# Token statistics from a column of the turning product and squares on ScalarE, and scaled masks on ScalarE

## The chip, the cores and the metric

The kernel runs on one core of a Trainium2 chip. The metric is the device time of one execution in microseconds; three runs of the kernel before gave 329.45, 329.61 and 334.69, with a median of 329.61 us.

## What the reference computes

An input of 8 images, 256 channels and 16x16 pixels goes through two residual blocks.

First block: a layer norm over channels; then, for groups of 8 channels, a gate `g = x * sigmoid(rows) * sigmoid(columns)`, its group norm, a 3x3 depthwise convolution with a pointwise one behind it, and a frequency feature (the magnitude of a 2-D Fourier transform, averaged and resized). The pixel weights are

```
wts = sum_c s1[c] * x2[c] + sum_c s2[c] * x1[c]     # x1: normed gate, x2: convolution; s1, s2: softmaxes
z   = gx * sigmoid(wts + freq_feat)
x   = x + z
```

Second block: each of the 2048 pixels is a token of 256 channels, `t`. It is layer-normed over its channels, `(t - mean) / sqrt(var + 1e-5)`; a router of 8 logits picks the best 2 of 8 experts; each expert is a 256-1024-256 MLP with gelu; the weighted sum is added to `t`.

## The kernel before

The work is in stages, and each engine's instruction list is written out by hand; semaphores order the engines. Up to about 56 us (times are from the start of the profiled span) x is loaded, normed, turned and transformed. The **map stage** follows, from 56 to 90 us: a loop over the 8 images that makes the pixel weights, z, the turned z, the tokens t and the router's logits. Then the router picks experts, the table of tokens by expert is built (to 106 us), and 39 tiles of up to 128 tokens pass through the experts (from 112 us to the end), while POOL gathers rows and adds results to the output by indirect DMAs.

In the map stage, for image u (two channel halves, t = 2u and 2u+1):

- TensorE runs `rest(u)`: the convolution's spread (L787), two products of a mask scaled by a coefficient, `coefw`, with the gate (L791), the frequency term (L794). Then it runs `back(u-2)` (L826): z of image u-2 times a `turner` (an identity beside the 8 router columns), which gives z turned to token order, 128 columns, with the router's share of z in 8 more columns. The convolution's taps for image 7, `taps(7)` (L778), stand between `rest(2)` and `back(0)`; all others come before the loop. `taps(7)` waits until ScalarE has done `shift(5)`, as it writes the bank that `shift(5)` reads.
- ScalarE runs `sigmoids(u)` (L653), for u = 0, 1, 4, 5 a `shift` (three copies out of a bank of taps, L626), and from u = 6 on `rows(u-6)` (L660, L661): the router's sigmoids and the scaled token rows `xn`. The other `rows` follow the loop.
- VectorE runs `apply_gate` (L1222, z = x * sigmoid), `weigh` (L1210, the scaled masks of image u+2, four buffers), then for image u-2 `z_logits` (L1232), `add_x` (L1237, the token t = x + z) and `stats_t` (L1243 and L1246: mean and variance of the 256 channels of each token, two blocks of 128 tokens). After the loop it runs `z_logits(7)`, the top-2 selection (L1270 to L1280, twelve short operations one behind the other), `add_x(7)`, `stats_t(7)`, and then the table (L1298 to L1356).
- POOL makes the frequency term's input `rf` (L519) and, five images behind, `scales` (L482 to L488): -mean and the power -1/2 of the variance.
- `back(b)` waits for `add_x(b-2)`, as the two share banks, and for the z of its own image.

SP issues transfers in order: the tokens of images 0 to 6 (`out`, L436, behind each `add_x`), the rows `xn` of images 0 to 6 (`rows_out`, L432, each behind its `rows` on ScalarE), the tokens of image 7, then, behind the expert order `perm` from VectorE, two quarters of the first expert's weights (L408), `rows_out(7)`, two more quarters, and eight biases (L425, L427). ScalarE splits each quarter into a high part (`split_hi`, L571) and VectorE into a low part (L989); after four of them ScalarE copies the first turned tile (`turned_hi(0)`, L669), VectorE makes its low part (L1391) and TensorE begins the experts (L918). POOL's first gather (L541) waits for the table (L1356) and for all `out` and `xn` transfers.

Of the kernel before, what the change touches and what calls it, by code (L numbers as in the profile page):

```python
# [27 lines left out]
ALU = mybir.AluOpType  # L28
ACT = mybir.ActivationFunctionType
AX_X = mybir.AxisListType.X  # L30
F32 = mybir.dt.float32
# [5 lines left out]
P = 128  # L37
# [41 lines left out]
NBIAS = 4  # L79
SCALES_BEHIND = 5  # L80
MULTIPLES = 1.5 * P * 2 ** 23
EARLY_GATES = 10
GATES_AT_ONCE = 3
DVE_GATES = 13
# [26 lines left out]
def build(nc, x_tok, const, const16, params, w1, w2, b2, out):  # L111
    with ExitStack() as ctx:
        def sb(name, shape, dt=F32):
            return ctx.enter_context(nc.sbuf_tensor(name, shape, dt))

        def sem(name):
            return ctx.enter_context(nc.semaphore(name))
# [47 lines left out]
        def place(n, at, size):  # L165

            return wt[:, n * EXPERT + at:n * EXPERT + at + size]

        turner = place(1, 0, 2 * HALVES * (P + E)).bitcast(F32).rearrange("p (a n) -> p a n", a=HALVES)
        wgc = turner.rearrange("p a n -> p (a n)")[:, P:P + 2 * E].rearrange("p (a e) -> p a e", a=HALVES)  # L170
        behind_xn = 2 * NBLK * XC - EXPERT
        hot = place(3, behind_xn, 2 * NBLK * P).rearrange("p (r q) -> p r q", q=2 * NBLK)
        wide = behind_xn + 2 * NBLK * P
# [41 lines left out]
        bterm = sb("bterm", [P, NT])  # L215
        bias = sb("bias", [P, NT])
        fm = sb("fm", [P, NT, H])
        tmv = sb("tmv", [P, NBLK, 2])
        trs64 = sb("trs64", [P, NBLK])
        minus_half = sb("minus_half", [P, NBLK])  # L220
        lg = sb("lg", [P, NBLK, E])
# [55 lines left out]
        dev_c = sem("dev_c")  # L277
        var_g = sem("var_g")
        dev_g = sem("dev_g")
        var_t = sem("var_t")  # L280
        tr_done = sem("tr_done")
        tr_copied = sem("tr_copied")
        padded = sem("padded")
# [178 lines left out]
        def _(pool):  # L462
# [8 lines left out]
            g = nc.gpsimd  # L471
            pool.wait_ge(cst_in, 16)
            for a in range(HALVES):
                turned_ident = turner[:, a, a * E:a * E + P]
                ins = g.tensor_copy(turned_ident, cc("ident"))
            ins.then_inc(turner_set, 1)
            pool.wait_ge(pad_zero, 1)
            def scales(b):

                at = slice(2 * b, 2 * b + 2)  # L480
                pool.wait_ge(var_t, b + 1)
                g.tensor_scalar(shift64[:, at], tmv[:, at, 0], -1.0, None, ALU.mult)  # L482
                g.tensor_scalar(trs64[:, at], tmv[:, at, 1], EPS_G, 1.0 / XS ** 2, ALU.add, ALU.mult).then_inc(pool_step, 1)
                pool.wait_ge(pool_step, 2 * b + 1)
                g.tensor_tensor(out=trs64[:, at], in0=trs64[:, at], in1=minus_half[:, at], op=ALU.pow)\
                    .then_inc(pool_step, 1)
                pool.wait_ge(pool_step, 2 * b + 2)
                g.tensor_tensor(out=shift64[:, at], in0=shift64[:, at], in1=trs64[:, at], op=ALU.mult).then_inc(trs_done, 1)  # L488

            for b in range(POOL_PADS):  # L490
                pool.wait_ge(tr_copied, b + 1)
# [75 lines left out]
        def _(act):  # L567
# [48 lines left out]
            def shift(u):  # L616

                if u == 0:
                    act.wait_ge(pad_zero, 2)
                act.wait_ge(taps_mm, TAP_ORDER.index(u) + 1)  # L620
                if u >= 4:
                    act.wait_ge(map_done, u - 3 if u < 6 else u - 1)
                for r in range(TAPS):
                    q = slice(32 * r, 32 * r + 32)
                    src, dst, n = max(r - 1, 0), max(1 - r, 0), H - abs(r - 1)
                    a = nc.scalar.activation(  # L626
                        shifted[slot_of(u)][q, :].rearrange("p (t h w) -> p t h w", t=2, w=W)[:, :, dst:dst + n, :],
                        ps[q, TAP_BANK[u], :].rearrange("p (t h w) -> p t h w", t=2, w=W)[:, :, src:src + n, :],
                        ACT.Copy)
                a.then_inc(shift_done, 1)  # L630
# [14 lines left out]
            def sigmoids(u):  # L645

                act.wait_ge(map_done, u + 1)
                for t in (2 * u, 2 * u + 1):
                    if t == 0:
                        act.wait_ge(coef_done, 5)  # L650
                    if t >= 2:
                        act.wait_ge(z_done, t - 1)
                    nc.scalar.activation(sig[:, t % 2, :], ps[:, WB[u % 2], (t % 2) * PX:(t % 2 + 1) * PX],  # L653
                                         ACT.Sigmoid, bias=bias[:, t:t + 1]).then_inc(sig_done, 1)

            def rows(b):

                act.wait_ge(trs_done, b + 1)
                for k in (2 * b, 2 * b + 1):
                    nc.scalar.activation(xn[:, k, C:XC], lg[:, k, :], ACT.Sigmoid, scale=trs64[:, k:k + 1])  # L660
                    nc.scalar.activation(xn[:, k, 0:C], xt[:, k, :], ACT.Identity, bias=shift64[:, k:k + 1],  # L661
                                         scale=trs64[:, k:k + 1]).then_inc(xn_done, 1)
# [7 lines left out]

            for u in range(B):
                sigmoids(u)
                if u in (0, 1, 4, 5):
                    shift(u + 4 if u < 2 else u + 2)
                if u > SCALES_BEHIND:
                    rows(u - SCALES_BEHIND - 1)
            for b in range(B - SCALES_BEHIND - 1, B):
                rows(b)
            nc.scalar.activation(warm[:, :], eps_c, ACT.Gelu_apprx_tanh)
            for h in range(QUARTERS_FIRST):  # L680
# [22 lines left out]
        def _(pe):  # L703
# [79 lines left out]
            def rest(u):  # L783
                if u >= 2:
                    pe.wait_ge(sig_done, 2 * u - 2)
                pe.wait_ge(shift_done, u + 1)
                pe.matmul(ps[:, WB[u % 2], :], cst[0:96, CONST["spread"]], shifted[slot_of(u)][0:96, :],  # L787
                          start=True, stop=False)
                for t in (2 * u, 2 * u + 1):
                    pe.wait_ge(coef_done, t + 1 if t < 4 else t + 2)  # L790
                    pe.matmul(ps[:, WB[u % 2], (t % 2) * PX:(t % 2 + 1) * PX], coefw[:, t % 4, :], gated[:, t, :],  # L791
                              start=False, stop=False)
                pe.wait_ge(rf_done, 2 * u + 2)
                pe.matmul(ps[:, WB[u % 2], :], wfpd[:, :], rf[:, u % 2, :], start=False, stop=True)\  # L794
                    .then_inc(map_done, 1)
# [18 lines left out]
            def back(b):  # L814

                if b == 0:
                    pe.wait_ge(turner_set, 1)
                    pe.wait_ge(gate_sig, 2)
                if b == 1:
                    pe.wait_ge(shift_done, 5)  # L820
                if b >= 2:
                    pe.wait_ge(t_done, b - 1)
                pe.wait_ge(z_done, 2 * b + 2)
                for k in range(2):
                    for a in range(HALVES):
                        m = pe.matmul(ps[:, BACK[b % 2] + k, a * P:(a + 1) * P + E],  # L826
                                      z[:, 2 * b + a, k * P:(k + 1) * P], turner[:, a, :], start=(a == 0),
                                      stop=(a == HALVES - 1), skip_group_check=True)
                m.then_inc(zt_done, 1)
# [146 lines left out]
        def _(dve):  # L976
# [228 lines left out]
            v.tensor_scalar(bterm[:, :], bterm[:, :], pcol[:, 15:16], None, ALU.add).then_inc(small_ready, 1)  # L1205
            def weigh(t):

                if t >= 4:
                    dve.wait_ge(map_done, t // 2 - 1)
                v.tensor_scalar(coefw[:, t % 4, :], cc("blocks"), coef[:, t:t + 1], None, ALU.mult).then_inc(coef_done, 1)  # L1210

            dve.wait_ge(dve_step, steps[0])
# [11 lines left out]

            def turned(b):

                return ps[:, BACK[b % 2]:BACK[b % 2] + 2, 0:HALVES * (P + E)].rearrange("p k (a n) -> p k a n", a=HALVES)[:, :, :, 0:P]

            def z_logits(b):

                dve.wait_ge(zt_done, b + 1)
                return v.tensor_tensor(out=lg[:, 2 * b:2 * b + 2, :], in0=ps[:, BACK[b % 2]:BACK[b % 2] + 2, P:P + E],  # L1232
                                       in1=xlg[:, 2 * b:2 * b + 2, :], op=ALU.add)

# [1 line left out]
                t = xt[:, 2 * b:2 * b + 2, :].rearrange("p k (a n) -> p k a n", a=HALVES)  # L1236
                v.tensor_tensor(out=t, in0=turned(b), in1=t, op=ALU.add).then_inc(t_done, 1)  # L1237

            def stats_t(b):

                dve.wait_ge(t_done, b + 1)
                for k in (2 * b, 2 * b + 1):
                    ins = v.bn_stats(bn6[:, k, :], xt[:, k, :])  # L1243
                link(ins)
                for k in (2 * b, 2 * b + 1):
                    ins = v.bn_aggr(tmv[:, k, :], bn6[:, k, :])  # L1246
                ins.then_inc(var_t, 1)

            for b in range(B + 2):
                if b < B:  # L1250
                    apply_gate(2 * b)
                    apply_gate(2 * b + 1)
                if b < 2:
                    field(b + 2)
                if b + 2 < B:
                    weigh(2 * b + 4)
                    weigh(2 * b + 5)
                if 2 <= b <= B:
                    z_logits(b - 2)
                    add_x(b - 2)  # L1260
                    stats_t(b - 2)


            link(z_logits(B - 1))
# [14 lines left out]
                    dve.wait_ge(logit_done, 1)  # L1279
            v.tensor_tensor(out=sel16[:, :, :], in0=pick[:, 0], in1=pick[:, 1], op=ALU.add).then_inc(sel_done, 1)  # L1280
            add_x(B - 1)
            stats_t(B - 1)
            dve.wait_ge(prefix_mm, 1)


# [230 lines left out]
```

## Time and profile before

| what | value |
|---|---|
| median of three runs | 329.61 us (329.45 to 334.69) |
| span of the profiled execution, first to last instruction | 328.0 us |
| TensorE busy / VectorE / ScalarE / POOL | 92% / 75% / 56% / 50% of the span |
| mean granted TensorE clock | 0.966 of full |
| indirect gathers, 39 | 1309 ns each on POOL (mean) |

The page lists no time of the profiled execution other than its span; the runs are timed from outside, and the two lower ones lie 1.5 and 1.6 us above that span. The shares of busy time are averages over all stages; for the map stage the timeline of each engine is read, and "idle before" in it says what ended a wait.

### The profile page before, as it was taken

What the parts mean: (1) busy time and instruction counts of PE and PEld (TensorE: products, weight loads), DVE (VectorE), ACT (ScalarE), POOL (GpSimd) and SP (SyncE); (2) the same over time, 40 slices, a digit from 0 to 9 for tenths busy, and PEclk for the clock granted to TensorE, in tenths of its full rate; (3) what the DMA queues carried; (4) which work ended last, traced back from release to release, by engine and by line L of the source; (5) the groups of instructions that cost most, each with busy time, mean ns of one, the idle gap of its engine ahead of it and who ended that gap; (6) DMA issues with size and microseconds to landing.
All of it is one profiled execution on the core that took longest, in us unless ns stands there. A gap on an engine that the chain in (4) does not pass through costs nothing.

```text
span 328.0 us, 8710 instructions
## 1 busy us (share of the span) xinstructions
PE 302.8 (92%) x3018; PEld 228.6 (70%) x3018; DVE 246.7 (75%) x669; ACT 182.4 (56%) x522; POOL 163.7 (50%) x165
## 2 busy tenths in 40 slices
PE   7999999999614889999999999999999999999992
PEld 7778634567513387888888888888888888877761
DVE  4998978669898599788888989897865656565541
ACT  4556486616865275666667676767444444445430
POOL 6324922437520625664347575657664545436343
PEclk9999999999955799999999999999999999999998
DMA  7500000002379576878777877884364343424321
GB/s 210 193 3 1 0 2 1 0 32 90 106 262 313 109 247 204 219 194 201 199 191 183 220 188 201 201 222 83 70 99 85 64 83 59 74 58 60 63 34 12
DMA packets 36362, 39.63 MB, mean 121 GB/s; under 512 B 8448, under 2 KB 32992, under 8 KB 36320
## 3 DMA queue, kind: packets, MB, share of 16 engines
q1 hardware_dynamic: 29344, 29.63, 30.3%
q0 software_dynamic: 6976, 9.46, 17.0%
q8 instruction: 25, 0.41, 0.5%
q14 instruction: 17, 0.14, 0.1%
HBM read 29.89 MB, written 9.18 MB: 119 GB/s over the span
## 4 chain that ended last, share of the span: by engine, by line
PE 72%; DMA 11%; DVE 11%; issue 2%; POOLq 1%; ACT 1%; POOL 0%
PE ps L933 16%; DMA out<-xt,idx 9%; PE ps L918 8%; PE ps L922 8%; PE ps L920 8%; PE ps L934 8%; PE ps L778 7%; PE ps L759 3%; PE ps L872 2%; PE ps L787 2%; PE ps L791 2%; PE ps L794 2%; DMA fb<-xn_rows,idx 2%; PE ps L731 1%; PE ps L826 1%
## 5 line engine op out<-in xcount | busy, mean ns | idle before, releaser
L696 ACT ACTIVATE fb<-ps,b1t 128x128 f32<-128x128 f32 (+7 forms) x312 | 82.0, 376 | 83.0 <-issue 80.7
L933 PE MATMUL ps<-wt,fb 128*128 x312 | 117.0, 379 | 0.0
L918 PE MATMUL ps<-fb,wt 128*128 128x128 f16 (+7 forms) x624 | 114.3, 214 | 2.4 <-DVE fb L1391 2.4
L922 PE MATMUL ps<-fb,wt 128*128 128x128 f16 (+7 forms) x624 | 114.3, 214 | 0.0
L920 PE MATMUL ps<-fb,wt 128*128 128x128 f16 (+7 forms) x624 | 114.2, 214 | 0.0
L553 POOL DMA_INDIRECT out<-xt,idx x39 | 66.7, 1711 | 82.8 <-DMA out<-xt,idx 39.6
L934 PE MATMUL ps<-wt,fb 128*128 x312 | 85.0, 272 | 0.0
L918 PEld LDWEIGHTS ps<-fb,wt 128*128 x624 | 61.0, 98 | 32.6 <-issue 2.8
L541 POOL DMA_INDIRECT fb<-xn_rows,idx x39 | 51.0, 1309 | 28.5 <-issue 11.3
L920 PEld LDWEIGHTS ps<-fb,wt 128*128 x624 | 60.4, 98 | 3.3
L922 PEld LDWEIGHTS ps<-fb,wt 128*128 x624 | 60.4, 98 | 0.0
L1409 DVE TENSOR_SCALAR fb<-fb 128x1024 f16<-128x1024 f32 (+7 forms) x39 | 25.8, 661 | 26.7 <-ACT fb L696 26.7
L1411 DVE SCALAR_TENSOR_TENSOR fb<-fb 128x1024 f16<-128x1024 f32 (+7 forms) x39 | 44.1, 1130 | 1.3
L989 DVE SCALAR_TENSOR_TENSOR wt<-wt 128x1024 f16<-128x1024 f32 x32 | 38.2, 1216 | 0.0
L571 ACT ACTIVATE wt<-wt 128x1024 f16<-128x1024 f32 x32 | 34.3, 1107 | 4.0 <-DMA wt<-w 4.0
L1423 DVE SCALAR_TENSOR_TENSOR xt<-b2t,ps 128x256 f32<-128x256 f32 (+7 forms) x39 | 16.3, 418 | 22.9 <-PE ps L934 22.4
L933 PEld LDWEIGHTS ps<-wt,fb 128*128 128x128 f16 x312 | 30.5, 98 | 2.7
L934 PEld LDWEIGHTS ps<-wt,fb 128*128 128x128 f16 x312 | 30.5, 98 | 0.3
L778 PE MATMUL ps<-wt,fb 128*96 128x512 f32 x48 | 21.8, 599 | 0.0
L519 POOL TENSOR_TENSOR fb<-cst,fm 128x256 f32<-128x256 f32 x16 | 10.7, 689 | 21.9 <-PE ps L794 12.9
L669 ACT ACTIVATE fb<-ps 128x256 f16<-128x256 f32 (+7 forms) x39 | 16.1, 414 | 8.1 <-PE ps L872 8.1
L1426 DVE CUSTOM_DVE_ANT_0 xt<-ps,xt,gates 128x256 f32<-128x256 f32 (+7 forms) x39 | 18.8, 483 | 1.4
(208 smaller groups left out, 402.9 us busy)
## 6 DMA issues: line engine op xcount, KB each, us to landing
wt<-w SPq DMA_DIRECT2D x32, 512.0 KB, 3.9
b2t<-b SPq DMA_DIRECT2D x39, 128.0 KB, 3.5
xn_rows<-wt SPq DMA_DIRECT2D x8, 264.0 KB, 3.3
out<-xt SPq DMA_DIRECT2D x8, 256.0 KB, 2.1
xt<-x_tok SPq DMA_DIRECT2D x4, 256.0 KB, 4.5
xt<-x_tok SPq DMA_DIRECT2D x2, 512.0 KB, 7.6
b1t<-params SPq DMA_DIRECT2D x39, 4.0 KB, 2.6
fb<-xn_rows,idx POOLq DMA_INDIRECT x39, 3.8
```

The lines of the kernel that those rows point to most:

```text
L541: nc.gpsimd.indirect_dma_start(out=xg[0:ROWS[i], g, :], out_offset=None, in_=xn_rows, in_offset=bass.IndirectOffsetOnAxis(ap=idx[0:ROWS[i] ...
L553: nc.gpsimd.indirect_dma_start(out=out, out_offset=bass.IndirectOffsetOnAxis(ap=idx[0:ROWS[i], i:i + 1].bitcast(U32), axis=0), in_=yb[0:RO ...
L571: nc.scalar.activation(quarter(h, 0), staged(h), ACT.Copy, scale=WS).then_inc(hi_done, 1)
L696: a = nc.scalar.activation(hid[:, s, f * P:f * P + ROWS[n]], h_ps(s)[:, f * P:f * P + ROWS[n]], ACT.Gelu_apprx_tanh, bias=b1t[:, n % NBIAS ...
L778: m = pe.matmul(ps[0:96, TAP_BANK[u], :], tapw[:, k, :], xln_pad[:, 2 * u:2 * u + 2, 1:1 + H, k:k + W], start=(k == 0), stop=(k == TAPS - 1))
L918: pe.matmul(dst, hi, xT[:, s, c * P:c * P + rows], start=(c == 0 and f % 4 == 0), stop=False, skip_group_check=True)
L920: pe.matmul(dst, hi, xT[:, s, (2 + c) * P:(2 + c) * P + rows], start=False, stop=False, skip_group_check=True)
L922: m = pe.matmul(dst, lo, xT[:, s, c * P:c * P + rows], start=False, stop=(c == DC - 1), skip_group_check=True)
L933: pe.matmul(y_ps(s), hhi[:, s, f * P:(f + 1) * P], w, start=(f == 0), stop=False)
L934: m = pe.matmul(y_ps(s)[:, 0:C], hlo[:, s, f * P:(f + 1) * P], hi, start=False, stop=(f == FC - 1))
L989: v.scalar_tensor_tensor(out=quarter(h, 1), in0=staged(h), scalar=WS, in1=quarter(h, 0), op0=ALU.mult, op1=ALU.subtract).then_inc(lo_done, 1)
L1411: v.scalar_tensor_tensor(out=lo, in0=full_h, scalar=HS, in1=hi, op0=ALU.mult, op1=ALU.subtract)\
```

## The change

Three things move in the map stage.

1. The `turner` gets a 137th column of 1/256 beside the eight router columns, so `back(b)` also gives the mean of z over channels. VectorE forms -mean(t) from it and the mean of x, which is there already (`minus_mean`, in `z_logits`).
2. `stats_t` is dropped from VectorE. ScalarE's new `deviations_t(b)` sums the squares of t - mean with two instructions of 128x256 with an accumulated output, and POOL's `scales` works from that sum (one instruction of its four goes). `deviations_t(u-3)` stands in the loop from u = 3 on; those of images 5, 6 and 7 stand between the `rows` behind the loop.
3. `weigh(t)` for t = 4 to 15 goes from VectorE to ScalarE, right behind `sigmoids(u)`: `weigh(2u+4)` and `weigh(2u+5)`, ahead of `shift`.

```diff
-        turner = place(1, 0, 2 * HALVES * (P + E))...
+        turner = place(1, 0, 2 * HALVES * (P + EM))...          # EM = E + 1
+        wgm = turner...[:, P:P + 2 * EM].rearrange("p (a e) -> p a e", a=HALVES)
+        wgc = wgm[:, :, 0:E]
 # POOL
+            nc.gpsimd.memset(wgm[:, :, E:EM], 1.0 / C).then_inc(turner_set, 1)
             def scales(b):
                 pool.wait_ge(var_t, b + 1)
-                g.tensor_scalar(shift64[:, at], tmv[:, at, 0], -1.0, None, ALU.mult)
-                g.tensor_scalar(trs64[:, at], tmv[:, at, 1], EPS_G, 1.0 / XS ** 2, ALU.add, ALU.mult).then_inc(pool_step, 1)
+                g.tensor_scalar(trs64[:, at], ssq[:, at], 1.0 / (C * XS ** 2), EPS_G / XS ** 2, ALU.mult, ALU.add)\
+                    .then_inc(pool_step, 1)
...
-                g.tensor_tensor(out=shift64[:, at], in0=shift64[:, at], in1=trs64[:, at], op=ALU.mult).then_inc(trs_done, 1)
+                g.tensor_tensor(out=shift64[:, at], in0=minus_mean[:, at], in1=trs64[:, at], op=ALU.mult).then_inc(trs_done, 1)
 # ScalarE
+            def weigh(t):
+                act.wait_ge(map_done, t // 2 - 1)
+                nc.scalar.activation(coefw[:, t % 4, :], cc("blocks"), ACT.Copy, scale=coef[:, t:t + 1])\
+                    .then_inc(weighed, 1)
+            def deviations_t(b):
+                act.wait_ge(t_done, b + 1)
+                act.wait_ge(mean_t, b + 1)
+                for k in (2 * b, 2 * b + 1):
+                    a = nc.scalar.activation(squares[:, k, :], xt[:, k, :], ACT.Square, bias=minus_mean[:, k:k + 1],
+                                             accum_out=ssq[:, k:k + 1])
+                a.then_inc(var_t, 1)
             for u in range(B):
                 sigmoids(u)
+                if 2 * u + 4 < NT:
+                    weigh(2 * u + 4)
+                    weigh(2 * u + 5)
                 if u in (0, 1, 4, 5):
                     shift(u + 4 if u < 2 else u + 2)
+                if u >= 3:
+                    deviations_t(u - 3)
                 if u > SCALES_BEHIND:
                     rows(u - SCALES_BEHIND - 1)
-            for b in range(B - SCALES_BEHIND - 1, B):
+            deviations_t(B - 3)
+            rows(2)
+            deviations_t(B - 2)
+            rows(3)
+            rows(4)
+            deviations_t(B - 1)
+            for b in range(5, B):
                 rows(b)
 # TensorE, rest(u)
-                    pe.wait_ge(coef_done, t + 1 if t < 4 else t + 2)
+                    if t < 4:
+                        pe.wait_ge(coef_done, t + 1)
+                    else:
+                        pe.wait_ge(weighed, t - 3)
 # TensorE, back(b): 128 + EM columns in place of 128 + E
 # VectorE
             def z_logits(b):
                 dve.wait_ge(zt_done, b + 1)
+                v.scalar_tensor_tensor(out=minus_mean[:, 2 * b:2 * b + 2], in0=ps[...P + E:P + EM]...,
+                                       scalar=-1.0, in1=mv[:, 2 * b:2 * b + 2, 0],
+                                       op0=ALU.mult, op1=ALU.subtract).then_inc(mean_t, 1)
-            def stats_t(b):
-                dve.wait_ge(t_done, b + 1)
-                for k in (2 * b, 2 * b + 1):
-                    ins = v.bn_stats(bn6[:, k, :], xt[:, k, :])
-                link(ins)
-                for k in (2 * b, 2 * b + 1):
-                    ins = v.bn_aggr(tmv[:, k, :], bn6[:, k, :])
-                ins.then_inc(var_t, 1)
             for b in range(B + 2):
...
-                if b + 2 < B:
-                    weigh(2 * b + 4)
-                    weigh(2 * b + 5)
                 if 2 <= b <= B:
                     z_logits(b - 2)
                     add_x(b - 2)
-                    stats_t(b - 2)
...
             add_x(B - 1)
-            stats_t(B - 1)
             dve.wait_ge(prefix_mm, 1)
```

## Rows read from the trace of the kernel before

**Rows 1.** Busy time by stretch: us, busy us of each engine (instructions), clock, DMA share, GB/s.
```profile
71.00:78.00 7.00, 7.00 (x34) 4.87 (x34) 6.51 (x20) 3.24 (x8) 5.70 (x13) 1.00 0.12 41
107.00:113.00 6.00, 5.20 (x16) 1.77 (x13) 2.77 (x4) 1.41 (x2) 5.08 (x4) 0.68 0.59 119
```

**Rows 2.** Chain of waits, map stage to first gather: start us, us, what.
```profile
64.34 2.77 PE ps L778 x6
...
86.09 0.61 DVE xt L1237
...
89.58 0.30 DVE best L1270
...
95.11 0.19 DVE fb L1298
...
106.57 5.38 DMA fb<-xn_rows,idx
```

**Rows 3.** ScalarE's timeline, images 0 and 1: start us, us, line, operation, [idle before].
```profile
59.22 0.84 ACT L653 ACTIVATE fb<-ps,bias 128x256 f32<-128x256 f32 x2 [4.35 <-PE ps L794]
59.95 1.72 ACT L626 ACTIVATE fb<-ps 32x480 f32<-32x480 f32 x3
61.80 0.84 ACT L653 ACTIVATE fb<-ps,bias 128x256 f32<-128x256 f32 x2
62.53 1.72 ACT L626 ACTIVATE fb<-ps 32x480 f32<-32x480 f32 x3
```

**Rows 4.** The same timeline: eight instructions of 128x128 in the expert stage.
```profile
116.65 2.18 ACT L696 ACTIVATE fb<-ps,b1t 128x128 f32<-128x128 f32 x8 [1.69 <-PE ps L922]
```

**Rows 5.** ScalarE's timeline, images 4 to 7 and the rows behind.
```profile
77.69 0.84 ACT L653 ACTIVATE fb<-ps,bias 128x256 f32<-128x256 f32 x2 [1.06 <-PE ps L794]
...
81.20 0.84 ACT L653 ACTIVATE fb<-ps,bias 128x256 f32<-128x256 f32 x2 [1.06 <-PE ps L794]
81.93 0.30 ACT L660 ACTIVATE wt<-lg,trs 128x8 f32<-128x8 f32 x1
82.12 0.59 ACT L661 ACTIVATE wt<-xt,shift,trs 128x256 f32<-128x256 f32 x1
82.61 0.29 ACT L660 ACTIVATE wt<-lg,trs 128x8 f32<-128x8 f32 x1
...
84.71 0.84 ACT L653 ACTIVATE fb<-ps,bias 128x256 f32<-128x256 f32 x2 [1.31 <-PE ps L794]
...
97.66 0.58 ACT L661 ACTIVATE wt<-xt,shift,trs 128x256 f32<-128x256 f32 x1
```

**Rows 6.** The same timeline: an early sigmoid with its table load, and a square.
```profile
28.10 1.28 ACT L582 ACT_TABLE_LOAD   x1
...
30.85 0.43 ACT L614 ACTIVATE fb<-ps 128x288 f32<-128x288 f32 x1
```

**Rows 7.** The same timeline: a 128x1 instruction, the fourth quarter, the first turned tile.
```profile
54.66 0.20 ACT L643 ACTIVATE warm<-eps 128x1 f32<-128x1 f32 x1
...
106.97 1.06 ACT L571 ACTIVATE wt<-wt 128x1024 f16<-128x1024 f32 x1 [0.33 <-DMA wt<-w]
112.47 0.38 ACT L669 ACTIVATE fb<-ps 128x256 f16<-128x256 f32 x1 [4.44 <-PE ps L872]
```

**Rows 8.** SP's timeline behind the map stage: start us, us, line, transfer.
```profile
94.16 0.50 SPq L436 DMA_DIRECT2D out<-xt  x1
97.40 0.95 SPq L408 DMA_DIRECT2D wt<-w  x2
98.40 0.42 SPq L432 DMA_DIRECT2D xn_rows<-wt  x1
```

**Rows 9.** TensorE's and VectorE's timelines: turned z, its logits, the experts' counts.
```profile
66.96 1.09 PE L826 MATMUL ps<-wt 128*128 128x136 f32 x8
...
93.64 1.13 PE L849 MATMUL ps<-sel,c 128*128 128x128 f16 x16
...
68.08 0.17 DVE L1232 TENSOR_TENSOR lg<-ps,xlg 128x16 f32<-128x16 f32 x1 [1.54 <-PE ps L826]
```

More of the change, by code:

```diff
@@ L81 @@
 MULTIPLES = 1.5 * P * 2 ** 23
+EM = E + 1
 EARLY_GATES = 10
@@ L167, in place @@
             return wt[:, n * EXPERT + at:n * EXPERT + at + size]
-        turner = place(1, 0, 2 * HALVES * (P + E)).bitcast(F32).rearrange("p (a n) -> p a n", a=HALVES)
-        wgc = turner.rearrange("p a n -> p (a n)")[:, P:P + 2 * E].rearrange("p (a e) -> p a e", a=HALVES)
+        turner = place(1, 0, 2 * HALVES * (P + EM)).bitcast(F32).rearrange("p (a n) -> p a n", a=HALVES)
+        wgm = turner.rearrange("p a n -> p (a n)")[:, P:P + 2 * EM].rearrange("p (a e) -> p a e", a=HALVES)
+        wgc = wgm[:, :, 0:E]
+        squares = place(0, 0, 2 * NBLK * C).bitcast(F32).rearrange("p (k c) -> p k c", c=C)
         behind_xn = 2 * NBLK * XC - EXPERT
@@ L217, in build @@
         fm = sb("fm", [P, NT, H])
-        tmv = sb("tmv", [P, NBLK, 2])
+        minus_mean = sb("minus_mean", [P, NBLK])
+        ssq = sb("ssq", [P, NBLK])
         trs64 = sb("trs64", [P, NBLK])
@@ L279, in build @@
         dev_g = sem("dev_g")
+        mean_t = sem("mean_t")
         var_t = sem("var_t")
+        weighed = sem("weighed")
         tr_done = sem("tr_done")
@@ L473, in _ @@
             for a in range(HALVES):
-                turned_ident = turner[:, a, a * E:a * E + P]
-                ins = g.tensor_copy(turned_ident, cc("ident"))
-            ins.then_inc(turner_set, 1)
+                turned_ident = turner[:, a, a * EM:a * EM + P]
+                g.tensor_copy(turned_ident, cc("ident"))
+            nc.gpsimd.memset(wgm[:, :, E:EM], 1.0 / C).then_inc(turner_set, 1)
             pool.wait_ge(pad_zero, 1)
@@ L825, in back @@
                     for a in range(HALVES):
-                        m = pe.matmul(ps[:, BACK[b % 2] + k, a * P:(a + 1) * P + E],
+                        m = pe.matmul(ps[:, BACK[b % 2] + k, a * P:(a + 1) * P + EM],
                                       z[:, 2 * b + a, k * P:(k + 1) * P], turner[:, a, :], start=(a == 0),
@@ L1206, in weigh @@
             def weigh(t):
-                if t >= 4:
-                    dve.wait_ge(map_done, t // 2 - 1)
                 v.tensor_scalar(coefw[:, t % 4, :], cc("blocks"), coef[:, t:t + 1], None, ALU.mult).then_inc(coef_done, 1)
@@ L1225, in turned @@
             def turned(b):
-                return ps[:, BACK[b % 2]:BACK[b % 2] + 2, 0:HALVES * (P + E)].rearrange("p k (a n) -> p k a n", a=HALVES)[:, :, :, 0:P]
+                two = ps[:, BACK[b % 2]:BACK[b % 2] + 2, 0:HALVES * (P + EM)]
+                return two.rearrange("p k (a n) -> p k a n", a=HALVES)[:, :, :, 0:P]
             def z_logits(b):
                 dve.wait_ge(zt_done, b + 1)
+                v.scalar_tensor_tensor(out=minus_mean[:, 2 * b:2 * b + 2],
+                                       in0=ps[:, BACK[b % 2]:BACK[b % 2] + 2, P + E:P + EM].rearrange("p k e -> p (k e)"),
+                                       scalar=-1.0, in1=mv[:, 2 * b:2 * b + 2, 0],
+                                       op0=ALU.mult, op1=ALU.subtract).then_inc(mean_t, 1)
                 return v.tensor_tensor(out=lg[:, 2 * b:2 * b + 2, :], in0=ps[:, BACK[b % 2]:BACK[b % 2] + 2, P:P + E],
```

## The prediction

> **What bounds the kernel now.** First the busy time by stretch. In the map stage TensorE is busy 7.00 of 7 us while VectorE has 6.51 and ScalarE 3.24 [rows 1]: TensorE sets the pace of 3.5 us an image, VectorE is nearly full but behind it, and ScalarE seems to have half its time free. So work taken from VectorE in the loop buys nothing there. Then the chain of waits, to see where another engine takes over [rows 2]. It stays on TensorE through `taps(7)` at 64.34 until the sigmoids of image 7 at 84.71 [rows 5]. From there it is VectorE's: `add_x(5)` at 86.09, two images of `stats_t` and `add_x` before the last logits, top-2 from 89.58, the table from 95.11, and the first gather at 106.57, which lands 5.38 us later. Last ScalarE's timeline at both ends of the loop, since its free half lies unevenly: in images 0 and 1 it runs with no gap (59.22, 59.95, 61.80, 62.53) [rows 3], and ahead of the sigmoids of images 5, 6 and 7 it idles only 1.06, 1.06 and 1.31 us [rows 5].
>
> The span here is 328.0 us; the runs have a median of 329.61, so 1.6 us lie around it. I add a change in the chain to 329.6. Behind the gather all is a chain (tiles on TensorE, the last additions to the output), so a later first tile moves the end by as much.
>
> **Prices.** A scaled mask on ScalarE is 128x128. Eight instructions of that shape take 2.18 us [rows 4], 0.27 each, the lower bound. Upper bound: the row sigmoid and token row, 8 and 256 columns, run 0.19 and 0.49 from start to start [rows 5], so 0.34 at 128. I take 0.28, near the row of the same shape; a pair is 0.56 (0.54 to 0.68).
> One image of squares is two instructions of 128x256, each with its accumulator read out. The sigmoid of that shape gives a lower bound: 0.73 us from the first of a pair to the next work [rows 3], so 0.37 each and nothing for the read. Upper bound: the token row's 0.59 in full and another small instruction of 0.20 [rows 5, 7], 0.79 each. No row shows a read on ScalarE; I put a small instruction, 0.20, on a main one of 0.40. A pair is 1.2 (0.74 to 1.58).
> The Trainium skill ("ScalarE: Activation LUTs", section "What ACT_TABLE_LOAD costs") has 280 ns plus 0.833 ns a column for an instruction with a pointer operand, overlapping the next by 93. By that alone a square would be 0.40 and the masks 0.29, a pair of squares 0.8, and the sum below 330.4 in place of 331.5.
>
> **Masks ahead of the shifts: +1.1 us.** `weigh(4)` to `weigh(7)` go in front of `shift(4)` and `shift(5)`, in the stretch where ScalarE has no gap. `shift(5)` ends at 62.53 + 1.72 = 64.25 [rows 3] and `taps(7)` starts at 64.30 in TensorE's timeline, or 64.34 in the chain [rows 2]: there is 0.05 of cover. Four masks are 4 x 0.28 = 1.12, so `taps(7)`, and behind it in TensorE's queue `back(0)`, `rest(3)` and every later image, start 1.1 us later (1.0 to 1.3). VectorE, which is thereby freed, was not what TensorE waited for. Later masks and `shift(6)`, `shift(7)` are needed more than a microsecond after they are made, so they cost TensorE nothing.
>
> **ScalarE behind, images 4 to 7: +1.3 us.** The idle times before the sigmoids of images 5, 6 and 7 add up to 3.43 us, and they move along with TensorE. Into them go a pair of masks and a pair of squares in image 4, again in image 5, and a pair of squares in image 6: 2 x 0.56 + 3 x 1.2 = 4.7. The excess of 1.3 (0 to 2.7) reaches the sigmoids of image 7, where nothing covers it: z of image 7, `back(7)` and the logits hang on them. Image 3 has its own gap before it and is left out.
> What is queued behind the new wait on POOL: `scales(b)` now waits for ScalarE's sum, and `rf(7)` stands behind `scales(1)`; it is needed at the end of `rest(7)`, some 2 us after it can be made. One POOL instruction less an image is off the path too.
>
> **VectorE's tail: -1.25 us, and -0.25.** From 84.71 to the top-2 at 89.58 are 4.87 us. Without statistics: `add_x(5)` ends at 86.09 + 0.61 = 86.70; one small operation of at most 0.17 [rows 9] ahead of it makes it 86.87; `back(7)`, which waits for it, gives its logits 68.08 - 66.96 = 1.12 later as image 0 did [rows 9], and `add_x(6)` fits beneath it; mean and logits are 2 x 0.17. That is 88.33, 1.25 sooner. What is late next is `back(7)`, no longer VectorE. The last `stats_t(7)` lies beside the experts' counts on TensorE, which end at 93.64 + 1.13 = 94.77 [rows 9], so of the time up to 95.11 some 0.25 goes.
> The 137th column is 1/136 of 8 x 0.93 us, 0.05 in all, and is left out; so is POOL's small fill, long before its use.
>
> The table is thus 1.1 + 1.3 - 1.25 - 0.25 = 0.9 us later (-0.5 to +2.5).
>
> **Transfers behind ScalarE: +1.0 us.** After the sigmoids of image 7 ScalarE has four pairs of squares and seven images of rows at 2 x 0.68 = 1.37 [rows 5]. The rows of image 6 ended at 84.71 + 0.73 + 6 x 1.37 = 93.7; now at 84.71 + 2.4 + 0.73 + 4 x 1.2 + 8.2 = 100.8. SP's queue is in order: behind `rows_out(6)` come the tokens of image 7 (94.16 before), the first two quarters (97.40), `rows_out(7)` (98.40) [rows 8] and two quarters more. They go to about 101.3, 101.9, 102.9 and 103.5, 4.5 us later. The fourth quarter was copied by 106.97 + 1.06 = 108.0 and the first turned tile began on ScalarE at 112.47 [rows 7], behind it in its queue, so 4.4 us covered it; the table's 0.9 is added to that cover, so the quarters alone just fit. But the first gather, from 107.5, now shares the DMA engines with them: they were 59% busy from 107 to 113 [rows 1], and about 2 MB move into that stretch. `rows_out(7)` must land before it as well, from 102.9, within 4.6 us. I put 1.0 on the gather's 5.38 [rows 2] (0 to 2.5).
>
> Sum: 0.9 + 1.0 = 1.9, so 329.6 + 1.9 = 331.5 us.
>
> **Rivals.**
> *ScalarE takes it, not slower.* If a pair of squares costs no more than 0.9, the excess at image 7 is at most 0.4 and VectorE's 1.5 outweighs 1.1 + 0.4. At the lower bounds the table comes 0.5 sooner and the gather is as before: 329.1; with masks at 0.19 each, 328.8. For it: ScalarE's 3.24 of 7 us [rows 1]. Against: the gaps lie in the wrong images, and a read of the accumulator costs something. Chance 0.25.
> *The weights become the bound.* With squares at 1.58 a pair the rows of image 6 end 10 us later than before and the quarters go 7.6 us later, 3.2 over the 4.4 that covered them; ScalarE copies the first turned tile only behind the fourth quarter. That and a crowded gather give 333.4, up to 334.6. It decides from quarters more than 5.3 us later. Chance 0.19.
> *Table loads.* If squares belonged to another function set than the sigmoids, images 0 to 4 would need ten loads of 1.28 us [rows 6], and at most a few of them fit into gaps: about 341. Against it, after a load for sigmoids at 28.10 a square runs at 30.85 with no load between [rows 6]. The Trainium skill ("ScalarE: Activation LUTs", section "Table sets: the hidden batching unit") says that tables come as sets and a function of another set costs a new load. Chance 0.02.
> *It removes less than it says*: the mean column saves nothing by itself, and were the statistics' cover complete the tail would not shorten; but they stand in the chain by name [rows 2]. Chance 0.01, near 332.5.
>
> **The numbers.** Forecast 0.53, 331.5 (330.3 to 333). The range takes in most of the first rival and half of the second: 329.0 to 333.8. Within 2% is 323.0 to 336.2, about what a measurement of this kernel can tell from no change; only table loads or transfers far worse than bounded leave it upward (0.04), and nothing here gains 6.6 us (0.01).
>
> **What would show it.** In the trace after: a gap on TensorE of about 1 us before `taps(7)`, released by ScalarE; four masks ahead of `shift(5)`; no idle time on ScalarE before the sigmoids of images 6 and 7, and these at about 87.1; top-2 about 3.6 us behind them; the first weights issued near 102; a first gather over 6 us. The prediction is wrong if `taps(7)` does not wait, if a pair of squares takes under 0.9, or if the gather keeps its 5.4 us.

## The result, and the profile after

The changed kernel takes 335.14 us (334.84 to 335.38), the one before 329.63 in the same runs: a ratio of 1.0154, interval 1.0125 to 1.0184 (95%). Ratios and intervals leave out executions in a slower state of the chip and medians do not, so the two need not agree. It is slower by 5.5 us, about three times the 1.9 us that were forecast, and above the range. The profiled span is 333.2 us against 328.0. A late tile moves all behind it: from the fourth tile on, each is turned 5.21 us later than before, so the whole loss lies ahead of that tile.

The map stage first. TensorE's timeline of the changed kernel, then ScalarE's, then VectorE's (start us, us, line, operation, [idle before and what ended it]):

```profile
65.36 2.82 PE L810 MATMUL ps<-wt,fb 128*96 128x512 f32 x6 [1.01 <-ACT fb L632]
...
73.05 0.50 ACT L673 ACTIVATE wt<-xt,minus_mean 128x256 f32<-128x256 f32 x1
73.45 0.19 ACT L673 ACTIVATION_READ_ACCUMULATOR wt<-xt,minus_mean 128x1 f32 x1
73.55 0.50 ACT L673 ACTIVATE wt<-xt,minus_mean 128x256 f32<-128x256 f32 x1
...
86.69 0.82 ACT L659 ACTIVATE fb<-ps,bias 128x256 f32<-128x256 f32 x2
...
100.39 0.60 ACT L682 ACTIVATE wt<-xt,shift,trs 128x256 f32<-128x256 f32 x1
...
110.74 1.06 ACT L577 ACTIVATE wt<-wt 128x1024 f16<-128x1024 f32 x1 [0.45 <-DMA wt<-w]
...
90.29 0.29 DVE L1294 TENSOR_REDUCE best<-lg 128x16 f32<-128x128 f32 x1
...
106.59 0.26 DVE L1379 SCALAR_TENSOR_TENSOR idx<-ps,cst,found 128x40 int32<-128x40 f32 x1
```

`taps(7)` waits 1.01 us for ScalarE's `shift(5)`; it was at 64.30 in the same timeline before. The sigmoids of image 7 start at 86.69 with no idle time before them, against 84.71 after a gap of 1.31 [rows 5]: 2.0 late, half from TensorE's gap, half from ScalarE's own load. Top-2 follows 3.60 us behind and not 4.87, so at 90.29 it is only 0.7 late, and the table, done at 106.85, only 0.6. The engines lost 0.6 us in all. The row that ends the table in the kernel before, and TensorE's rows around its first turned tile (a turn transposes the gathered rows of a tile; the 16 products ahead of it are idle ones, which only keep TensorE busy):

```profile
106.00 0.26 DVE L1356 SCALAR_TENSOR_TENSOR idx<-ps,cst,found 128x40 int32<-128x40 f32 x1
...
105.55 6.21 PE L866 MATMUL ps<-c 128*128 128x512 f16 x16
112.00 0.44 PE L872 MATMUL ps<-cst,fb 128*128 128x128 f32 x2 [0.24 <-DMA fb<-xn_rows,idx]
```

The rest is lost behind the table. The chain of waits of the changed kernel (start us, us, what):

```profile
99.65 0.36 SPq L438
100.01 0.04 issue
100.06 0.47 SPq L442
...
101.54 0.37 SPq L414
...
102.54 5.25 DMA xn_rows<-wt
107.81 0.04 POOLq L538
107.86 0.86 issue
108.72 7.27 DMA fb<-xn_rows,idx
115.99 0.04 issue
116.03 0.70 PE ps L907 x2
116.76 0.40 ACT fb L690
...
119.22 0.44 PE ps L907 x2
```

The chain does not pass VectorE's table at all: from ScalarE's last rows it goes through SP's queue to `rows_out(7)` (issued at 102.54, 5.25 us to land) and to the gather, which starts at 108.72, 2.15 later than before, though its table was ready at 106.85. The gather then takes 7.27 us and not 5.38 [rows 2] and lands 4.04 late. The last step is the clock. Busy time by stretch, changed kernel (columns as in rows 1, so the granted clock is the third number from the end), under TensorE's rows:

```profile
106.14 6.27 PE L901 MATMUL ps<-c 128*128 128x512 f16 x16
116.03 0.69 PE L907 MATMUL ps<-cst,fb 128*128 128x128 f32 x2 [3.62 <-DMA fb<-xn_rows,idx]
...
112.00:116.00 4.00, 0.42 (x2) 0.00 (x0) 0.00 (x0) 0.00 (x0) 2.27 (x3) 0.87 0.69 163
116.00:120.00 4.00, 2.92 (x22) 2.47 (x23) 1.56 (x2) 0.70 (x2) 0.00 (x0) 0.50 0.08 27
```

TensorE's idle products end at 112.4, it waits 3.6 us for the gather, and the granted clock is half (1.2 GHz) when the first tile comes: the turn takes 0.69 us instead of 0.44, and in TensorE's timeline the second turn begins 3.0 us after the first instead of 2.2. By stretches of 1 us the idle products themselves begin at half clock; it rises to full between 111 and 112, is full to 114, 0.98 from 114 to 115 and half from 115 on. So tile 0 is turned 4.03 late, tile 1 4.85, tile 2 6.18, and from tile 3 on all are 5.21 late. The sum: 0.6 (table) + 1.55 (gather's start) + 1.9 (gather's length) + 1.15 (clock) = 5.2.

### The profile page after: what moved, and what is told of

It is laid out like the page before. It is cut to its first block, busy times and chain, and to the rows that moved or that the text cites. A ratio compares the mean times of both kernels' runs of the same rounds, so it can differ in the third digit from the quotient of the medians.

```text
span 333.2 us, 8719 instructions
## 1 busy us (share of the span) xinstructions
PE 305.6 (92%) x3018; PEld 231.0 (69%) x3018; DVE 236.6 (71%) x633; ACT 193.5 (58%) x566; POOL 162.4 (49%) x158
## 4 chain that ended last, share of the span: by engine, by line
PE 66%; DMA 14%; ACT 9%; DVE 6%; issue 4%; POOLq 1%; SPq 1%; POOL 0%; ACTq 0%
PE ps L968 16%; DMA out<-xt,idx 9%; PE ps L953 8%; PE ps L957 8%; PE ps L955 8%; PE ps L969 8%; PE ps L810 6%; PE ps L791 3%; PE ps L907 2%; DMA fb<-xn_rows,idx 2%; ACT wt L682 2%; ACT wt L673 2%; DMA xn_rows<-wt 2%; ACT fb L632 2%; PE ps L763 1%
## 5 line engine op out<-in xcount | busy, mean ns | idle before, releaser
L953 PE MATMUL ps<-fb,wt 128*128 128x128 f16 (+7 forms) x624 | 115.9, 216 | 1.4 <-DVE fb L1414 1.4
L955 PE MATMUL ps<-fb,wt 128*128 128x128 f16 (+7 forms) x624 | 115.8, 216 | 0.0
L957 PE MATMUL ps<-fb,wt 128*128 128x128 f16 (+7 forms) x624 | 115.8, 216 | 0.0
L559 POOL DMA_INDIRECT out<-xt,idx x39 | 67.7, 1736 | 81.0 <-DMA out<-xt,idx 45.5
L547 POOL DMA_INDIRECT fb<-xn_rows,idx x39 | 51.7, 1326 | 32.3 <-issue 11.0
L1414 DVE TENSOR_TENSOR fb<-ps,fb 128x256 f16<-128x256 f32 (+7 forms) x39 | 15.4, 395 | 7.0 <-ACT fb L690 7.0
```

Source lines behind the costliest of these rows:

```text
L547: nc.gpsimd.indirect_dma_start(out=xg[0:ROWS[i], g, :], out_offset=None, in_=xn_rows, in_offset=bass.IndirectOffsetOnAxis(ap=idx[0:ROWS[i] ...
L559: nc.gpsimd.indirect_dma_start(out=out, out_offset=bass.IndirectOffsetOnAxis(ap=idx[0:ROWS[i], i:i + 1].bitcast(U32), axis=0), in_=yb[0:RO ...
L953: pe.matmul(dst, hi, xT[:, s, c * P:c * P + rows], start=(c == 0 and f % 4 == 0), stop=False, skip_group_check=True)
L955: pe.matmul(dst, hi, xT[:, s, (2 + c) * P:(2 + c) * P + rows], start=False, stop=False, skip_group_check=True)
L957: m = pe.matmul(dst, lo, xT[:, s, c * P:c * P + rows], start=False, stop=(c == DC - 1), skip_group_check=True)
```

## The experiments

Two theories stood against each other at first: *transfers* (only 0.6 us come from the engines, the rest from what ScalarE's longer tail does to SP's queue) and *ScalarE* (its lateness is the cause and the transfers follow). Ratios are to the kernel before on the same chip. Traces start up to 0.9 us apart; where it matters, starts are compared after taking that off, by the first sigmoids of the map stage.

**Order of SP's queue.** In the changed kernel, the tokens of image 7 and two quarters of weights ahead of the rows of images 5 to 7:

```diff
                 if b == B - 2:
-                    for early in range(B - 1):
+                    for early in range(B - 3):
                         rows_out(early)
             ...
             for h in range(DC):
                 load(h)
-            rows_out(B - 1)
+            for b in range(B - 3, B):
+                rows_out(b)
```

> The changed kernel, with SP's queue in another order: the tokens of image 7 and the first two quarters of weights go ahead of the rows of images 5 and 6, so they no longer wait for ScalarE's tail. Theory 'transfers' (of the 5.2 us, 0.6 come from the engines up to the table, 1.55 from the gather's wait for the rows of image 7, 1.9 from the gather beside the weights, 1.1 from TensorE's lower clock after the gap that this leaves): first quarters at about 97.5, rows of image 7 land by 104.5, the gather starts at 107.2 and lands near 113, no half-clock stretch behind it, and the time is 330.5 us (329.9 to 331.5). Rival 'ScalarE' (its lateness in the map stage is the whole cause, transfers only follow): over 334. Rival 'sharing' (the gather suffers from whatever moves beside it, in any order): start at 107.2, landing after 114, 332.5.

333.57 us, ratio 1.0109 (1.0080 to 1.0139), where 330.5 was expected. This trace starts 0.28 later. The gather's start came forward by 1.0 of the 1.55 us (108.00 less 0.28, against 108.72): the rows of image 7, issued at 101.3, still took 5.8 us to land, and it starts 0.9 after them. The length did not fall:

```profile
108.00 7.10 DMA fb<-xn_rows,idx
115.15 0.45 PE ps L908 x2
```

Order alone is worth 1.2 us at the first turn and 1.5 from the fourth on. The third theory of the expectation ('sharing'), that the gather suffers from what moves beside it, gains: first quarters 3 us earlier did not shorten it.

**Masks back on VectorE** (part 3 undone: `weigh` of image u+2 behind `apply_gate` again, `rest` waits for VectorE).

> The changed kernel with the scaled masks back on VectorE; means and squares stay on ScalarE. Theory 'transfers': the gap ahead of taps(7) goes (1.06 us) and the sigmoids of image 7 start at 84.7, 2.0 sooner than in the changed kernel, as the squares alone (0.98 a pair) fit the idle times; top-2 near 88.3, the table 2.0 sooner; but ScalarE's tail and SP's queue stay as long, so the gather still waits for the rows of image 7 and shares with the weights: 333.1 us (332.5 to 333.7). Rival 'ScalarE': without the lateness the statistics' gain shows, 328.2.

334.13 us, ratio 1.0147 (1.0109 to 1.0184), above the expected range; the profiled run had 333.15. This trace starts 0.16 later. No gap before `taps(7)`, table 1.9 us sooner than in the changed kernel, yet the first tile is turned 2.2 later than in the kernel before. Chain of waits:

```profile
100.76 5.71 DMA xn_rows<-wt
107.40 6.89 DMA fb<-xn_rows,idx
114.33 0.70 PE ps L895 x2
```

That fells *ScalarE* as the whole cause: with the map stage's lateness gone the statistics' gain does not show, as the gather waits for the rows of image 7 whatever the table does.

**More idle products** (`for k in range(32)` in place of 16 ahead of the first turn).

> The changed kernel with 32 instead of 16 idle products on TensorE between the table's products and the first turned tile, so that TensorE runs on until about 116. Theory 'transfers': the granted clock is full when the first tile arrives, its turn takes 0.45 and not 0.70, the 12 products before the second turn 0.7 and not 1.5: 1.1 us less, 334.0 us (333.7 to 334.4); the gather lands as before at 116. Rival (the slow first products come from late weights, not from the clock): 335.1, no change.

Stretches of this run, beside those of the changed kernel above:

```profile
112.00:116.00 4.00, 3.19 (x16) 1.28 (x13) 0.00 (x0) 0.07 (x1) 2.56 (x3) 1.00 0.73 160
116.00:120.00 4.00, 2.96 (x51) 2.84 (x50) 2.85 (x10) 0.77 (x2) 0.00 (x0) 1.00 0.21 47
```

The 32 products end at 114.9 and leave a wait of 0.81. The clock is full, 51 products run from 116 to 120 where 22 ran, and the shift against the kernel before stays at 3.68 us from the first tile to the 21st instead of growing by 1.2. So the slow first products are the clock's. The time, 334.91 (ratio 1.0166, 1.0123 to 1.0209), does not show it: in the profiled run TensorE waited 0.68 for the gather of the 22nd tile, and 0.9 of the gain went there. Why that one was late, these runs don't tell.

**Masks alone**, on the kernel before (part 3 only).

> The kernel before with the masks alone moved to ScalarE, ahead of the shifts; statistics stay on VectorE. Theory 'transfers': taps(7) starts 1.06 us later and every later image with it; the masks of images 4 and 5 fit ScalarE's idle times, so the sigmoids of image 7 are 1.06 late, VectorE's tail and all transfers behind are shifted by the same 1.06: 330.7 us (330.4 to 331.1), gather about 5.4 us. Rival 'VectorE' (taking work from VectorE shortens an image and pays the gap back): 329.6 or less.

331.52 us, ratio 1.0045 (1.0008 to 1.0082), 0.4 above the expected range; all tiles 1.25 later.

```profile
65.39 2.82 PE L788 MATMUL ps<-wt,fb 128*96 128x512 f32 x6 [1.01 <-ACT fb L627]
...
107.72 5.48 DMA fb<-xn_rows,idx
```

The gap ahead of `taps(7)` and nothing else: the gather has its old length. VectorE's freed time pays nothing back.

The next four ask what makes the gather long. Its length was near 5.4 us where the eight bias transfers were all issued before it started, and 6.7 to 7.3 where some were issued beside it.

**Rows of image 7 ahead of all weights**, biases as they were:

```diff
+            rows_out(B - 1)
             sp.wait_ge(perm_done, 1)
             for h in range(DC):
                 load(h)
-            rows_out(B - 1)
```

> The changed kernel with the rows of image 7 sent ahead of all weights, so that they land before the table is ready; quarters and biases keep their place behind. Theory 'biases' (the first gather lands when the eight bias transfers behind the weights have drained, some 5.5 us after the last of them is issued, whenever it starts itself): the gather starts at 107.2, 1.5 sooner, and still lands at 115 to 116.5, since the biases end at 110 or later: 335.2 us (334.6 to 336). Rival 'rows' (the wait for the rows of image 7 is a term of its own): landing near 114.4 and 333.5 us.

333.54 us, ratio 1.0109 (1.0024 to 1.0194). This trace starts 0.86 sooner, so its 106.27 is 107.1:

```profile
106.27 1.24 POOL L547 DMA_INDIRECT fb<-xn_rows,idx  x1 [8.92 <-DVE idx L1379]
...
113.32 0.44 PE L907 MATMUL ps<-cst,fb 128*128 128x128 f32 x2 [2.67 <-DMA fb<-xn_rows,idx]
```

The gather waits for the table again, starts 1.6 sooner and lands 1.8 sooner: the rival 'rows' was right, the wait is a term of its own. Sent ahead of the weights, the rows of image 7 landed in 2.4 us, against 5.25 between the quarters. The gather's length stays at 7 us. It landed 4.4 us after the last bias was issued (108.86), where 'biases' had some 5.5: the theory fails in this form, that the landing hangs on the biases alone.

**Biases late**: only the first tile's two ahead of it, in the changed kernel:

```diff
-            for i in range(NBIAS):
-                biases(i)
+            biases(0)
+            sp.wait_ge(xT_mm, 1)
+            biases(1)
             sp.wait_ge(xT_mm, 2)
             for h in range(NSTG, NSTG + QUARTERS_FIRST):
                 load(h)
+                if h < NSTG + 2:
+                    biases(2 + h - NSTG)
```

> The changed kernel with only the first tile's two biases behind the weights; those of tiles 1 to 3 are sent once the first and the second tile have been turned. Theory 'biases': the gather still starts at 108.7, for the rows of image 7, but lands about 113, 3 us sooner; TensorE waits for it 1 us instead of 3.6, so its clock does not fall behind the idle products: 331.0 us (330.4 to 332). Rival 'weights' (the gather suffers from the weight quarters beside it): lands at 115 or later, 334.5.

330.87 us, ratio 1.0040 (1.0004 to 1.0077).

```profile
109.97 1.70 POOL L550 DMA_INDIRECT fb<-xn_rows,idx  x1 [11.65 <-DMA xn_rows<-wt]
...
113.50 0.44 PE L910 MATMUL ps<-cst,fb 128*128 128x128 f32 x2 [1.60 <-DMA fb<-xn_rows,idx]
```

The rows of image 7 landed even later here and the gather started at 109.97, yet it took 3.5 us, with the weight quarters issued before it at the same times. That points at the biases, six small transfers of 4 and 128 KB, as what made it 7 us long; as the gather also started 1.25 later, the comparison at an equal start stands below, with the kernel before. Which of the two sizes does it was not tried. After a wait of 1.60 the clock stayed full, and 3.7 of the 5.2 us were gone at the first four tiles' turns; 0.8 came back at the fifth, which waited 0.68 for its own gather. In the chain of waits that gather, issued at 121.87, takes 8.04 us.

**The same in the kernel before.**

> The kernel before, unchanged but for the order of the biases as in the run above. Theory 'biases': the gather starts at 106.6 and lands at about 111, 1 us sooner, in the kernel before too: 328.7 us (328.2 to 329.3). Rival 'weights': the gather was not held up there: 329.6.

330.07 against 329.87, ratio 1.0000 (0.9969 to 1.0030), where 328.7 was expected: a miss. The first tile was turned 1.17 sooner, but the fifth only 0.45. The chain of waits to the fifth turn goes through its gather, which took 7.96 us with weights and biases issued beside it:

```profile
119.16 0.96 POOL L544 DMA_INDIRECT fb<-xn_rows,idx  x1 [5.11 <-DVE gates L1385]
...
127.16 0.44 PE L875 MATMUL ps<-cst,fb 128*128 128x128 f32 x2 [0.54 <-DMA fb<-xn_rows,idx]
```

Which of those transfers made it long, this run doesn't tell.

**Masks back, SP's order, biases late**, all three in the changed kernel.

> The changed kernel with three things: masks back on VectorE, the first two quarters and the tokens of image 7 ahead of the rows of images 5 to 7 in SP's queue, and the biases of tiles 1 to 3 late. Theory 'biases': the table is ready at 105.1 (as with the masks back alone), the rows of image 7 land by 104, the gather starts at 105.4 and lands at 109.5 to 110.5, against 112.0 in the kernel before: 327.8 us (327.0 to 328.6), under both kernels. Rival 'ScalarE tail' (the weights, later than before, hold the first tile behind the fourth quarter's copy): 329.5 or more.

328.34 us, ratio 0.9964 (0.9916 to 1.0011), an interval that takes in no change; in the trace all tiles are 1.74 to 1.87 sooner than in the kernel before.

```profile
84.77 0.84 ACT L663 ACTIVATE fb<-ps,bias 128x256 f32<-128x256 f32 x2 [0.20 <-PE ps L821]
...
88.39 0.29 DVE L1291 TENSOR_REDUCE best<-lg 128x16 f32<-128x128 f32 x1
...
105.63 1.62 POOL L551 DMA_INDIRECT fb<-xn_rows,idx  x1 [9.30 <-DVE idx L1376]
...
104.29 6.07 PE L893 MATMUL ps<-c 128*128 128x512 f16 x16
110.19 0.38 PE L899 MATMUL ps<-cst,fb 128*128 128x128 f32 x2
```

Here the statistics' gain is seen whole: the squares fit ScalarE's idle times (0.20 are left before the sigmoids of image 7), top-2 is at 88.39 instead of 89.58. The first turn has no idle time before it: it stands behind the 16 idle products, no longer behind the gather. That starts 0.6 after the table (105.00), though its row names the table: the rows of image 7, issued at 99.1 and 5.6 us on the way, land 0.9 ahead of it, so their wait is not quite gone. How much each of the three parts gives, this run does not tell.

**The last four** share one set of transfers: biases of tiles 2 and 3 behind the next weights (`if h >= NSTG + 2: biases(h - NSTG)`), 10 idle products, and SP's order as above where ScalarE's tail is long. They differ in the change.

Masks on ScalarE, but behind the shift (`weigh` after `shift` in the loop):

> The changed kernel with the masks on ScalarE but behind the shifts, and the transfers put in order: first two quarters and tokens of image 7 ahead of the rows of images 5 to 7, biases of tiles 1 to 3 late (those of 2 and 3 behind the next weights), and 10 instead of 16 idle products, as these end after the gather lands. Theory 'placement': no gap ahead of taps(7); the masks and squares of images 4 to 6 still make the sigmoids of image 7 about 0.9 late; table 0.5 sooner than in the kernel before, first tile turned near 110.1 against 112.0: 327.7 us (327.0 to 328.5). Rival 'weights' (tile 4 waits for the second expert's quarters in all of these four kernels): 328.5 or more, all four alike.

Masks on VectorE, means and squares as changed:

> As above with the masks back on VectorE; means and squares on ScalarE. Theory 'placement': table 1.45 sooner than before, gather from 105.4, first tile turned near 108.9, 3.1 sooner: 326.5 us (325.8 to 327.5), the fastest of the four and 1.1 under the next run, which has the same transfers without the change. Rival 'weights': 328.5, like the others.

The kernel before:

> The kernel before with the same late biases and 10 idle products; its rows are in time, so SP's order stays. Theory 'placement': gather from 106.6 lands by 110, first tile turned 2.0 sooner: 327.6 us (327.0 to 328.5). Rival 'weights': 328.5 or more, since 0.8 of the 1.2 us gained at the first tile was lost at tile 4 when only the biases were moved.

The change whole, masks ahead of the shift:

> The change as it is, masks ahead of the shifts, with the same transfers and 10 idle products. Theory 'placement': what is left of the 5.2 us is the engines' share, 0.6 at the table, so it is 0.6 to 1 slower than the kernel before with the same transfers: first tile turned near 111.2, 328.6 us (328.0 to 329.5). Rival 'ScalarE' (its lateness costs more than the table shows): 330.5 or more.

| kernel, with the same transfers | median us | ratio to before | interval |
|---|---|---|---|
| masks behind the shift | 329.46 | 0.9974 | 0.9936 to 1.0013 |
| masks on VectorE | 327.69 | 0.9885 | 0.9838 to 0.9932 |
| the kernel before | 329.25 | 0.9960 | 0.9922 to 0.9997 |
| the change whole | 329.81 | 0.9957 | 0.9929 to 0.9986 |

The kernel before as it was had a median of 330.44 here. All four times missed the expectation upward, by 1.2 to 1.8 us, of which 0.8 is that higher median. The whole change went from 1.0154 to 0.9957 by transfers and idle products alone, with no engine's map stage touched, and is then level with the kernel before that has late biases and ten idle products too, so the 0.6 to 1 us expected between the two did not show. Three of the four are alike at 328.5 or more, as the rival 'weights' had it, but not for its reason: from the fourth turn to the fifth are 6.16 us with the masks behind the shift and in the kernel before with these transfers, 6.15 without, and neither waits there. Means and squares with the masks left on VectorE beat the kernel before as it was by 1.15% (0.7 to 1.6); that they also beat it with the same transfers is likely but not shown, as the two intervals just overlap. That the masks cost nothing behind the shift was wrong: the masks of image 2 still stand ahead of `shift(5)`, and half the gap stayed.

```profile
65.25 2.82 PE L814 MATMUL ps<-wt,fb 128*96 128x512 f32 x6 [0.56 <-ACT fb L636]
```

The kernel before with these transfers is the comparison for the biases: its gather starts when it did (106.61 for 106.57), behind the same weight quarters, and takes 3.74 us instead of 5.38. Its gain did not last: the ten idle products ended at 109.3, TensorE waited 1.14, the first turn still took 0.44, and then the granted clock fell to half: the second turn took 0.63, and of 1.61 us gained at the first tile 0.8 were left from the fourth on. With the masks behind the shift it fell too, between the second turn and the third. POOL's and TensorE's rows of the kernel before with these transfers, and its busy time by stretch (the clock is the third number from the end):

```profile
106.61 1.94 POOL L544 DMA_INDIRECT fb<-xn_rows,idx  x1 [9.87 <-DVE idx L1359]
...
110.39 0.44 PE L875 MATMUL ps<-cst,fb 128*128 128x128 f32 x2 [1.14 <-DMA fb<-xn_rows,idx]
...
110.00:112.00 2.00, 0.57 (x4) 0.33 (x5) 0.72 (x2) 0.38 (x1) 1.48 (x2) 0.94 0.26 68
112.00:116.00 4.00, 4.00 (x44) 3.93 (x43) 2.60 (x10) 0.38 (x1) 1.57 (x1) 0.60 0.57 137
```

## Why the prediction was right or wrong

*Masks ahead of the shifts, +1.1:* right. A gap of 1.01, and 1.0045 for the masks alone. A mask has a mean of 0.398 us and the pair moves the next instruction by 0.58 (0.56 taken).

*ScalarE behind, +1.3:* right in mechanism, 1.0 in size. The pair of squares moves the next work by 1.0, not 1.2: the read of the accumulator is a row of 0.19 us, but it begins 0.1 before its square has ended, and the next square 0.1 before the read has. By the price in the Trainium skill ("ScalarE: Activation LUTs", section "What ACT_TABLE_LOAD costs") such a main instruction is an estimated 0.49 us; the trace has 0.50 and agrees, and the read adds 0.09 from start to start to what that price gives. By that price alone the sum was below 330.4, further off than the forecast, so this was not the step that failed. No table load came for the squares.

*VectorE's tail, -1.25 and -0.25:* the first was right, top-2 came 3.60 behind the sigmoids (3.6 expected); of the second, 0.13 showed. The table came 0.6 late (0.9 expected; the smaller squares make the difference).

*Transfers behind ScalarE, +1.0 with bounds of 0 and 2.5:* this step failed; the runs show 3.45, above its upper bound: 1.55 of waiting for the rows of image 7, which had no price, and 1.9 of a longer gather. The move of SP's queue was right (weights at 101.5 for 101.9, rows of image 7 at 102.5 for 102.9), and so was the remark that these must land within 4.6 us; but they took 5.25, and no price was put on that. The trace before had the number: its transfer of the rows of image 7, issued between weight quarters as here, took 5.7 us to land, the slowest of the eight. From landing to the gather's start were another 0.9, against 0.3 after the table. The second half was a share of DMA time, put down to the weights; with the biases out of the way the gather takes 3.3 to 3.7 us. They moved by 4 us along with the queue, and the prediction did not follow them to the gather, though they stand in that queue behind the quarters.

*The clock, not in the sum:* 1.15. The prediction looked at nothing behind the gather but a chain that shifts. In the kernel before TensorE's idle products end 0.24 us before the first turn, and a gather 4 us later leaves a gap of 3.62.

The bounds upward were squares at 1.58 a pair and a gather 2.5 us longer; the squares took 1.0 and the gather 1.9 more, both inside. With the engines' 0.6 and the gather's 1.9 alone the sum is 332.1, within the range. The wait for the rows (1.55) and the clock (1.15), which no term priced, carried the time past it. The rival nearest to the time, the weights as the bound at 333.4 to 334.6, has another mechanism: ScalarE had copied the fourth quarter by 111.8, more than 4 us before the first turn.

## What to carry to other kernels

When an engine's tail grows, follow what its results release in every queue, transfer by transfer, down to the first consumer: here the engines' own loss was 0.6 us and the queue's 3.5. A cover by another transfer is priced with that transfer's own landing time from the trace, not with a median. And idle products ahead of a wait are a cover with an end: look at the granted clock at the first tiles whenever what they cover moves, in either direction.

## What the runs showed of the hardware

The indirect gather of the first tile took 6.65 to 7.27 us while transfers of 4 and 128 KB were issued on SP beside it (five runs), 5.38 and 5.48 when they had just been issued, and 3.26 to 3.74 when only the first two were there (three runs). A transfer of 264 KB of rows landed in 2.4 us ahead of the weight quarters of 512 KB and in 5.25 between them. The gather started 0.9 us after these rows had landed, but 0.3 after a table that came last. The Trainium skill ("DMA: Bandwidth & Descriptors", section "Queues, rings and completion order") has each DMA engine take turns between the queues that have work, a packet at a time; a gather twice as long beside small transfers fits that, but no run here looked into the turns themselves.

The granted clock was half at the first turn after waits of 3.62 and 3.70 us on TensorE, full at the first and half by the second after 3.71, 2.67 and 1.14, half only between the second and the third after 0.64, and full over the first three after 0.24, 0.81 and 1.60. So neither the length of the wait nor the number of idle products ahead of it decided it alone: the waits of 3.62 to 3.71 all stood behind 16 of them. What did, no run separates.
